# Register loads of the expert tiles' columns and rows moved ahead, and the later tile loops written out, in a decoder layer

### What is the reference?

```python
x = x + attention(layernorm(x), ...)          # 16 heads, dequantised weights
x = x + routed_ffn(layernorm(x), token_ids)   # 4 experts by token id
x = x + moe(layernorm(x), ...)                # the part that the change touches

def moe(x, router_w, bias, w_gate, w_up, w_down, sw_gate, sw_up, sw_down):
    E, K, H, I = 32, 4, 256, 128
    def _mlp(x, wg, wu, wd):
        return silu(x @ wg) * (x @ wu) @ wd
    xs = x.reshape(-1, h)                     # 1024 tokens
    scores = sigmoid(xs @ router_w.T)
    _, idx = top_k(scores + bias[None, :], K)
    w = take_along_axis(scores, idx, axis=1)
    w = w / (w.sum(-1, keepdims=True) + 1e-20)
    combine = zeros((T, E)).at[arange(T)[:, None], idx].add(w)
    out = sum(_mlp(xs, w_gate[e], w_up[e], w_down[e]) * combine[:, e, None] for e in range(E))
    return out + _mlp(xs, sw_gate, sw_up, sw_down)
```

### Which lines change?

Offsets of tiles 0 to 7 are loaded before the first trip. Tiles 8 to 23 still go through the ring of eight registers, loaded at tiles 6, 10, 14 and 18. The forty offsets of tiles 24 to 63 get a register each, on both engines, filled four at a time at tiles 7, 8, 9, 11, 12, 13, 15, 16, 17 and 19. No load is left from tile 20 on, and the loops over later trips become straight code.

```diff
+AHEAD_FROM = 3 * STEPS
+RING_AT = {6: 2, 10: 3, 14: 4, 18: 5}
+AHEAD_AT = {j: n for n, j in enumerate((7, 8, 9, 11, 12, 13, 15, 16, 17, 19))}
...
             def load_experts(word, first):
                 apart(pe)
-                pe.reg_load(at[first:first + PACK], column_of[0:1, bass.ds(word * PACK, PACK)])
-            def expert(tile):
-                return pe.snap(at[tile % STEPS], min_val=0, max_val=(NE - 1) * EW)
+                pe.reg_load(at[first:first + PACK], column_of[0:1, word * PACK:(word + 1) * PACK])
+            ahead = [pe.alloc_register(f"ahead{i}") for i in range(TILES - AHEAD_FROM)]
+            def load_ahead(word):
+                apart(pe)
+                start = AHEAD_FROM + word * PACK
+                pe.reg_load(ahead[word * PACK:(word + 1) * PACK], column_of[0:1, start:start + PACK])
+            def expert(j):
+                return pe.snap(at[j % STEPS] if j < AHEAD_FROM else ahead[j - AHEAD_FROM], min_val=0, max_val=(NE - 1) * EW)
...
-                    if u == 2:
-                        load_experts(it * 2 + 1, PACK)
-                    if u == PACK + 2 and not last:
-                        load_experts(it * 2 + 2, 0)
+                    if j in RING_AT:
+                        load_experts(RING_AT[j], RING_AT[j] % 2 * PACK)
+                    if j in AHEAD_AT:
+                        load_ahead(AHEAD_AT[j])
...
             load_experts(0, 0)
+            load_experts(1, PACK)
...
-            with pe.Fori(ROW_TRIPS, TRIPS - 1) as it:
+            for it in range(ROW_TRIPS, TRIPS - 1):
                 trip(it, 0, False)
...
             # VectorE: load_rows, load_ahead and row_of_tile in the same manner, from offset_of
...
-                                xT_all[:, :, bass.ds(dve.snap(at[u % STEPS], min_val=0, max_val=ROWS * SLOTS), SLOTS)]).then_inc(v_x, 1)
+                                xT_all[:, :, bass.ds(row_of_tile(j), SLOTS)]).then_inc(v_x, 1)
...
             load_rows(0, 0)
+            load_rows(1, PACK)
...
-            with dve.Fori(ROW_TRIPS + 2, TRIPS - 1) as it:
+            for it in range(ROW_TRIPS + 2, TRIPS - 1):
                 trip(it, 0, False, {})
```

More of the change, by code:

```diff
@@ L1102, in trip @@
                         wait(pe, v_h, j - 1 + SH)
-                        gate_up(bG[u % 2][:, 0:2 * FI], expert(u), lambda kt: xT[:, u % 2, kt, :])
+                        gate_up(bG[u % 2][:, 0:2 * FI], expert(j), lambda kt: xT[:, u % 2, kt, :])
                     if not (first and u < 1) and u < steps + 1:
@@ L1112, in trip @@
                         wait(pe, a_y, 0 if first and u < 4 else j - 3)
-                        down(u - 2 + STEPS, expert(u - 2))
+                        down(u - 2 + STEPS, expert(j - 2))
             pe.wait_ge(v_r, R_TABLE)
             load_experts(0, 0)
+            load_experts(1, PACK)
             for n in range(5, SH):
@@ L1587, in load_rows, with load_ahead, row_of_tile @@
                 apart(dve)
-                dve.reg_load(at[first:first + PACK], offset_of[0:1, bass.ds(word * PACK, PACK)])
+                dve.reg_load(at[first:first + PACK], offset_of[0:1, word * PACK:(word + 1) * PACK])
+            ahead = [dve.alloc_register(f"later{i}") for i in range(TILES - AHEAD_FROM)]
+            def load_ahead(word):
+                apart(dve)
+                start = AHEAD_FROM + word * PACK
+                dve.reg_load(ahead[word * PACK:(word + 1) * PACK], offset_of[0:1, start:start + PACK])
+            def row_of_tile(j):
+                return dve.snap(at[j % STEPS] if j < AHEAD_FROM else ahead[j - AHEAD_FROM], min_val=0, max_val=ROWS * SLOTS)
             def row_copy(j, u):
@@ L1669, in trip @@
                     j = it * STEPS + u
[L1670 to L1673, removed]
+                    if j in RING_AT:
+                        load_rows(RING_AT[j], RING_AT[j] % 2 * PACK)
+                    if j in AHEAD_AT:
+                        load_ahead(AHEAD_AT[j])
                     if u in between:
```

### What did one profiled run look like?

How to read it: one execution, slowest core, us unless ns; L and a number is a source line. 1 busy time by engine, 2 the same in 40 slices (tenths; PEclk the granted TensorE clock), 3 DMA queues, 4 the chain that set the end, 5 groups by cost and what they waited for, 6 DMA issues and landing times.

```text
span 533.1 us, 11526 instructions
## 1 busy us (share of the span) xinstructions
PE 504.4 (95%) x3274; PEld 446.2 (84%) x3275; DVE 420.9 (79%) x1046; ACT 289.4 (54%) x793; POOL 201.4 (38%) x233
## 2 busy tenths in 40 slices
PE   7799999999999999999999998999987899999997
PEld 6688899899899898898898997788966588887886
DVE  6589988988988988988988987873789486676555
ACT  2566656656655656666656556354443244455552
POOL 3318621612513513503603600065500466526662
PEclk9999999999999999999999999799999899999999
DMA  7351211211211210211100792199910155436565
GB/s 192 96 172 42 88 31 31 69 30 30 69 30 31 69 30 30 69 30 39 59 0 0 261 326 86 52 304 308 285 62 19 50 144 164 155 110 189 180 180 167
DMA packets 59410, 56.99 MB, mean 107 GB/s; under 512 B 4128, under 2 KB 57072, under 8 KB 59248
## 3 DMA queue, kind: packets, MB, share of 16 engines
q1 hardware_dynamic: 55936, 48.03, 30.3%
q0 software_dynamic: 3168, 8.42, 6.0%
q10 hardware_dynamic: 272, 0.13, 0.1%
HBM read 46.21 MB, written 18.74 MB: 122 GB/s over the span
## 4 chain that ended last, share of the span: by engine, by line
PE 72%; DVE 16%; ACT 6%; issue 4%; POOL 1%; DVEq 0%; ACTq 0%; POOLq 0%
PE bank L788 15%; PE bank L789 15%; PE bank L790 15%; PE bank L962 11%; PE bank L970 5%; PE bank L868 4%; DVE qk_lo L1374 3%; DVE rmax L1382 3%; DVE nmax L1386 2%; ACT prob L1186 2%; ACT qk_hi L1178 2%; PE bank L1076 1%; PE bank L966 1%; DVE pT_lo L1414 1%; PE bank L794 1%
## 5 line engine op out<-in xcount | busy, mean ns | idle before, releaser
L1186 ACT ACTIVATE prob<-bank,nmax 128x256 f32<-128x256 f32 x128 | 59.6, 471 | 107.6 <-DVE nmax L1386 107.6
L604 POOL TENSOR_TENSOR w_lo<-st_c,w_hi 128x512 fp32r<-128x512 f32 x32 | 41.3, 1289 | 194.4 <-ACT w_hi L1149 194.4
L962 PE MATMUL bank<-moe_w,xT 128*128 x252 | 65.7, 383 | 0.9 <-DVE xT L1598 0.9
L1374 DVE SCALAR_TENSOR_TENSOR qk_lo<-bank,b_col,qk_hi 128x512 fp32r<-128x512 f32 x64 | 47.9, 748 | 16.2 <-ACT qk_hi L1178 15.4
L788 PE MATMUL bank<-hT_hi,w_lo 128*128 128x512 f32 x128 | 52.8, 412 | 5.9 <-DVE qk_lo L1374 2.9
L1382 DVE TENSOR_REDUCE rmax<-bank 128x2 f32<-128x512 f32 x64 | 43.9, 685 | 14.1 <-PE bank L790 14.0
L962 PEld LDWEIGHTS bank<-moe_w,xT 128*128 128x128 f32 x252 | 44.8, 190 | 8.0 <-issue 3.0
L686 POOL DMA_INDIRECT x_in<-h_dram,source x32 | 32.5, 1015 | 49.0 <-DVE source L1562 28.1
L789 PE MATMUL bank<-hT_lo,w_hi 128*128 128x512 f32 x128 | 50.7, 396 | 0.0
L790 PE MATMUL bank<-hT_hi,w_hi 128*128 128x512 f32 x128 | 50.4, 394 | 0.0
L1178 ACT ACTIVATE qk_hi<-bank,b_col 128x512 fp32r<-128x512 f32 x64 | 44.0, 688 | 7.7 <-PE bank L790 6.2
(11 more groups left out here) (220 smaller groups left out, 1549.0 us busy)
## 6 DMA issues: line engine op xcount, KB each, us to landing
y_dram<-ysb SPq DMA_DIRECT2D x63, 128.0 KB, 2.0
moe_w<-in_w_gate SPq DMA_DIRECT2D x8, 512.0 KB, 8.4
moe_w<-in_w_up SPq DMA_DIRECT2D x8, 512.0 KB, 7.7
moe_w<-in_w_down SPq DMA_DIRECT2D x4, 1024.0 KB, 8.6
st_c<-in_wq_codes SPq DMA_DIRECT2D x16, 128.0 KB
st_c<-in_wk_codes SPq DMA_DIRECT2D x16, 128.0 KB
st_c<-in_wv_codes SPq DMA_DIRECT2D x8, 256.0 KB
st_c<-in_wo_codes SPq DMA_DIRECT2D x8, 256.0 KB
```

Of the source, the lines that this page charges most:

```text
L962: mm = pe.matmul(o, xT_of(kt), w, start=kt == 0, stop=kt == KT - 1)
L1186: ex = act.activation(prob[:, i % 4, qt, :], bS[i % 2][:, qt * S:(qt + 1) * S], ACT.Exp, bias=nmax[:, i % 2, qt:qt + 1], scale=SCALE, accu ...
L1374: dve.scalar_tensor_tensor(out=qk_lo[:, hp, m, n * HALF:(n + 1) * HALF], in0=src[:, :], scalar=b_col[:, bass.ds(g_h + m * H, 1)], in1=qk_h ...
```

### What were the times without the change?

| | |
|---|---|
| time, median of 3 (lowest to highest) | 533.25 us (533.1 to 535.37) |
| the profiled execution's own time, and its span | 534.93 us, 533.1 us |
| TensorE busy (share) | 504.4 us (95%) |
| VectorE busy | 420.9 us (79%) |
| ScalarE busy | 289.4 us (54%) |
| GpSimd busy | 201.4 us (38%) |
| granted TensorE clock, mean | 0.99 |
| first and last start of the expert gate/up multiplies | 424.2 and 520.3 us |

### What happened to the run time?

The kernel needs nearly the same time, 0.31% less.

| | before | after |
|---|---|---|
| median of 20 runs (lowest to highest) | 534.29 us (532.95 to 537.76) | 532.86 us (531.15 to 536.25) |
| ratio, 95% interval | | 0.9969 [0.9954, 0.9984] |
| profiled execution, its span | 534.93 us, 533.1 us | 531.99 us, 530.3 us |

What follows compares the result with a forecast made beforehand. TensorE was taken to bound the expert stage, hardly waiting; 533.25 us less 1.4 us won plus 0.3 us given back made about 532.2 us, 0.2% less, range 531.4 to 533.6 us.

Steps and rivals of the forecast that it cites:

- 1.4 us won: Expert stage: 1.2 us from TensorE's broken beats in later trips, plus perhaps 0.2 us in the first trip.
- TensorE bounds the stage and hardly waits: Expert stage: an unloaded later tile repeats every 1.41 us on TensorE; only the few broken beats can be won.
- TensorE's own loads cost 0.20 us at three tiles of the loop: Later trips' loop: three tiles with TensorE's load show 1.06 us against 0.86 us in the chain, about 0.5 us together.
- VectorE's load is felt once, about 0.65 us: Later trips: one VectorE copy 0.75 us late starts a TensorE tile pair about 0.65 us late; other loads lie idle.
- Give-back of 0.3 us in trips 0 to 2: Tiles 6 to 19: added loads cost VectorE about 0.2 us each; seven to eight use up most of 0.57 us slack.
- First trip, 0.2 us: First trip: its third tile loses a load, perhaps 0.2 us more won.
- The feared case: VectorE's tiles 7 to 13: 0.75 us per load, 3.5 us lost in all, about 535 us; no separate chance given.

### Why was the prediction right?

**The outcome and its cause.** The kernel became 0.31% faster (interval 0.16 to 0.46%), because in the later trips TensorE no longer waits behind register loads, its own or VectorE's, nor behind a turn of its loop. The 32 steps from tile 30 to tile 62 fell from 46.33 to 45.02 us, to 1.407 us each with no break left. Of this, with rounding, 0.51 us were breaks behind TensorE's own loads at the third tiles of the looped trips 4 to 6, and 0.81 us stood at tile 40: 0.54 us from a late product of VectorE, behind its load at tile 38, and 0.27 us from TensorE's loop turning just there. With VectorE's half of the change alone the stretch lost 0.73 us, with TensorE's half alone 0.56 us. Against this stand 0.20 us given back where the loads now lie and 0.11 us won in the first six tiles: 1.23 us less in the stage. The forecast was 1.4 us won and 0.3 us given back, 0.2% less.

**TensorE bounds the stage and hardly waits.** Right. The upper bound of the gain followed from it: only the places where TensorE's beat, 1.41 us from one later tile to the next, was broken could be won, 1.3 us of 533.

**TensorE's own loads cost 0.20 us at three tiles of the loop, about 0.5 us.** The size was right: the three breaks were 0.19, 0.19 and 0.13 us. The reason was incomplete, for the forecast put them to the loads alone and said that the loop's turns showed no gap. With the loops written out and every load left in place, the breaks shrank to nothing, 0.06 and 0.08 us; with the loop kept and TensorE's loads in it left out, they were gone. So most of a break needs both, the load and the loop around it. The trace had a hint: trip 7 was straight code already and had a load at its third tile, with no break behind it.

The Trainium skill ("Runtime: NRT & Kernel Launch", Instruction fetch mechanics) says that a taken branch breaks the sequential prefetch of instructions, and that the engine stalls for a fetch when the target lies outside the two pages it holds. The traces do not decide whether this is at work: a turn cost 0.27 us at tile 40 and nothing at tile 48, and the break at tile 34 had its 0.19 us in the loop's first trip, which TensorE enters from straight code. That a fetch is late, no run here shows.

**VectorE's load is felt once, about 0.65 us.** Right that it was felt once in the kernel before; the size came out by luck. The loss at that place, tile 40, was 0.81 us, and with TensorE's loop written out and its loads moved, but VectorE's loads left, 0.54 us of it stayed. The other 0.27 us is the turn of TensorE's loop, which the forecast had at nothing; because the change also writes the loop out, the kernel won both. In that same run a second VectorE load, at tile 34, reached TensorE with 0.18 us, which TensorE's own break had covered before. These two are the tiles at which a reduction of 1.01 us follows VectorE's late copy and holds up the product behind it. VectorE's five other loads of trips 4 to 7 delayed the copy there by 0.28 to 0.51 us too and cost next to nothing, since the product behind them still came in time.

The Trainium skill ("DMA: Bandwidth & Descriptors", Latency and other measured facts) gives `tensor_load` a floor of about 600 ns. The register loads here, of four values from SBUF, held up VectorE's next copy by 0.28 to 0.75 us; the load's own length is not in the profile, so no run here shows the floor.

**Give-back of 0.3 us in trips 0 to 2.** Right in place and mechanism, 0.20 us in size. It is VectorE's: with VectorE's half of the change alone tiles 6 to 20 took 23.41 us as after the whole change, with TensorE's half alone 23.22 us, as before (23.21 us). Each added load cost VectorE about 0.2 us, as the forecast had it, and the slack between VectorE's copy and TensorE's use of it fell from 0.58 us at tile 6 to 0.14 us at tile 10. That took the loads of tiles 6 to 9, four and not seven or eight; then two steps of TensorE lasted about 0.1 us longer each, and the slack was 0.43 us again. The feared case, 0.75 us for every added load, did not come.

**First trip, 0.2 us.** Half of that: 0.11 us, from VectorE's load that left the third tile. VectorE's half alone gave 9.42 us for tiles 0 to 6, TensorE's half alone 9.51 us as against 9.52 us before.

**What stays open.** The ratio's 0.31% is 1.66 us, the stage shows 1.23 us; the difference is inside the interval (0.85 to 2.46 us). Runs with a mean clock of 0.99 differ by 1.35 us in span (532.54 and 531.19 us), but they come from two series, and that clock still leaves one kernel 2 us of spread. Neither half of the change, nor the loops alone, shows in the time by itself; what each is worth rests on one trace of each kernel. Why TensorE's loads take more of the weight load's lead at third tiles than at seventh tiles, and why VectorE's load at tile 38 holds it for 0.75 us in four kernels alike, while the one at tile 34 holds it for 0.33 us, was not tried.

### What carries over to other kernels?

Count the breaks of the bounding engine's beat before taking instructions out. Here the fourteen register loads in the stretch from tile 30 to 62 were worth 1.3 us together with the loop, because only those were felt that stood before a long instruction on VectorE, or at the third tile of a trip that TensorE ran as a loop. Moving such loads to an earlier stage costs the slack of that stage's second engine: compare the slack (0.58 us here) with the number of moved loads times their price (0.2 us) less what each tile has free. When two engines break the same beat, one break can hide another or make it larger (0.18 us hidden at tile 36, 0.27 us added at tile 40), so read the parts tile by tile; their sum alone can agree by chance.

### What did the runs show of the hardware?

- A load of four registers on TensorE's queue left the weight load a lead of 0.10, 0.05 and 0.03 us over its multiply, in place of 0.21 to 0.22 us, at the third tiles of three written-out trips, and lost 0.00, 0.06 and 0.08 us there; at the third tiles of the same trips run as a loop the lead was gone and 0.19, 0.19 and 0.13 us were lost.
- When weights start with their multiply, that tile's four multiplies spread over 1.12 to 1.13 us where 1.03 us is usual, and the next tile comes about 0.10 us later.
- Of the two turns of an eight-tile loop on TensorE the one that met a late product of VectorE (tile 40) cost 0.26 us, the other (tile 48) nothing.
- In all six traces the mean clock of the expert stage was 1.00; the lower clocks (0.87 to 0.96) lay in stretches ahead of it. With mean clocks of 0.978 to 1.0 the spans of one and the same kernel went from 530.4 to 535.8 us, four times what the change is worth.
